# Graph attention in groups that need not begin at a block of nodes: 141 groups with a running maximum become 123 independent ones

## The chip, the cores and the metric

The kernel runs on 1 core of a Trainium2 chip. The metric is device time in microseconds (us), the median of several executions. Before the change it is 1983.31 us, the median of 3 (1980.59 to 1987.41). Engine names: PE = TensorE (with PEld, its weight loads), DVE = VectorE, ACT = ScalarE, POOL = GpSimd, SP = SyncE, which here only issues DMAs.

## The reference, cut to what matters

One layer of graph attention and one mixture of experts. There are 3125 nodes with 256 values each, and 50000 edges with 18 attributes. 16 heads of 8 values for queries and keys, of 16 values for `v`.

```python
q, k, v = split(layernorm(x) @ Wqkv + bqkv)          # 128, 128, 256 columns
qe = q[s] * SCALE + (edge_attr @ Wq_rpe + bq_rpe)     # s = src, t = dst of an edge
ke = k[t]         + (edge_attr @ Wk_rpe + bk_rpe)
compat = einsum('ehd,ehd->eh', qe, ke)
attn = segment_softmax(compat, s)                     # over the edges of one node s
x = x + segment_sum(v[t] * attn, s)
x = x + experts(layernorm(x))                         # top 2 of 8, 256 -> 512 -> 256
```

## The kernel before, in words

**Sort.** The edges are sorted by source node. A histogram (L639, L1349) gives each node's count; each node gets a whole number of rows of 4 edge slots, and a record of every edge (target, source, attributes in parts) is scattered to DRAM, table `sorted_edges` (`rec_dram`), by 392 indirect DMAs on POOL (L535). DVE finds the places (`slots`, `counts`), one batch of 8 columns after the other, two batches (`pair`) in one turn of a loop. Beside it PE, DVE and ACT project the nodes, 25 blocks of 128, and SP stores keys and values as rows of `kv_table` (L405 to L410); the queries stay in SBUF, `q_tab` (`keep_queries`, L1168). Ahead of the sort SP fills all of `sorted_edges` with padding records (47 DMAs, L393).

**Attention.** A group is 128 rows of 4 slots, so 512 slots. Each block of 128 nodes begins a new group, and NG = 141 is the most groups there can be; groups that hold no edge are computed as well. Group g takes these steps: SP loads the records (`load_records`, two DMAs, L423); POOL gathers `kv_table` rows of the 512 targets in 4 indirect DMAs (L553), where a padding slot takes row 0; ACT makes a one-hot matrix of row against node (`onehots`); PE turns it and the attributes (`turn_edges`), and adds up queries and keys in banks 3 and 4 (`queries_keys`: 16 matmuls); ACT copies the keys (`keys`, L1248); DVE multiplies and sums (`products` L826, `scores` L832), takes the row maxima (L838); PE turns them (`turn_scores` L1484); DVE scans forward and back over the 128 rows for the maximum of each node (`maxima`, L849 and L857); PE turns the result (L1493, L1494), DVE subtracts (L867), ACT takes the exponential (L1255), DVE weighs the values (`weighted` L873), and PE adds up each node's rows in fp32 (`segment_sums`, L1507, 8 passes). A node may go on from one group into the next of its block, so the forward scan starts from the last maximum, PE turns how much the maximum grew (`growth`, L1500), ACT makes a factor of it (L1259), and DVE shrinks the block's sums by it and adds the new ones (`shrink` L883, `accumulate` L890) in the SBUF table `acc`.

The order is written out by hand: each engine runs one `step(g)` after the other, in which it works at groups g-1 to g+4. PE: `turn_maxima(g)`, `segment_sums(g-1)`, `growth(g)`, `turn_edges(g+3)`, `turn_scores(g+1)`, `queries_keys(g+2)`. DVE: `maxima(g)`, `shifts(g)`, `products(g+1)`, `shrink(g-1)`, `scores(g+1)`, `row_maxima(g+1)`, `accumulate(g-1)`, `weighted(g)`. Records and gathered rows have RING = 4 buffers. `queries_keys` and `shrink` read the group's block into a register (`value_load`).

**Norms, routing, experts.** After the last group SP loads the small weights and 7 MB of W2, b1 and b2 (L429 to L439). POOL divides the sums and adds them to x (L577, L581), DVE takes two norms and the routing of 5 chunks of 5 blocks, then 57 tiles of 128 rows pass through the experts.

## Time and profile before

| stage | from, to (us) | what paces it |
|---|---|---|
| input, histogram | 0 to 107 | DVE L639 and PE L1349 in turn |
| sort and projection | 107 to 645 | POOL's 392 scatters |
| attention | 645.37 to 1534.9 | 141 groups |
| norms, routing | 1535 to 1670 | DVE, POOL |
| experts, output | 1670 to 1983.5 | PE |

The profiled execution took 1985.22 us; its span is 1983.5 us. The page counts PE 1471.0 us busy (74%), DVE 1349.0 (68%), POOL 1110.1 (56%), ACT 665.9 (34%); the line of slices shows the DMA engines busy to 0.6 in attention and to 0.8 or 0.9 at its end. An engine's share over the whole span says little here, since every stage has its own limit: the reader should take the stage first and in it the steps of one group.

### The profile page before, as it was taken

Reading aid. Unit: us, or ns where it says so; the run is one execution under the profiler, and the core shown is the slowest. Engines: PE = TensorE matmul, PEld = TensorE weight load, DVE = VectorE, ACT = ScalarE, POOL = GpSimd, SP = SyncE. Lnnn points to the kernel's source line nnn. Section 1 sums busy time; section 2 is a strip of 40 time slices with the busy share of each in tenths; the row PEclk is TensorE's granted clock in tenths of the full one; section 3 lists DMA queues with packets and bytes.
Section 4 is the critical chain, followed back from the end, with each engine's and each line's share of the span. In section 5 each row is a group of like instructions: output and inputs, shape, how many; then the busy total and the mean of one; then the engine's idle time right before and its main releaser. Section 6 shows DMA issues by size and latency. Waiting matters only on the chain.

```text
span 1983.5 us, 41129 instructions
## 1 busy us (share of the span) xinstructions
PE 1471.0 (74%) x9029; PEld 1099.1 (55%) x9030; DVE 1349.0 (68%) x4340; ACT 665.9 (34%) x2265; POOL 1110.1 (56%) x1110
## 2 busy tenths in 40 slices
PE   3777777777774788888888888888776243999991
PEld 2565555555553566666666666666555242666660
DVE  8876666666666588888888888888766673444444
ACT  4233232323222444444444444444432111222220
POOL 1067777777777666666666666676552554212210
PEclk9966666666655799999999999999998555999996
DMA  9911111111111666666666666666984422111115
GB/s 262 342 30 33 33 35 33 33 32 37 33 32 37 174 173 175 172 174 170 171 175 173 166 178 173 170 177 170 147 148 81 151 80 94 56 56 58 55 51 205
DMA packets 142323, 235.10 MB, mean 119 GB/s; under 512 B 53045, under 2 KB 99770, under 8 KB 141914
## 3 DMA queue, kind: packets, MB, share of 16 engines
q0 software_dynamic: 53776, 155.75, 29.8%
q1 hardware_dynamic: 88522, 79.06, 13.7%
q8 instruction: 10, 0.16, 0.0%
q14 instruction: 15, 0.12, 0.0%
HBM read 180.79 MB, written 53.92 MB: 118 GB/s over the span
## 4 chain that ended last, share of the span: by engine, by line
PE 30%; issue 20%; DVE 20%; POOL 14%; DMA 7%; ACT 4%; DVEq 3%; ACTq 0%; POOLq 0%; SPq 0%
POOL sorted_edges L535 12%; PE bank L1591 6%; PE bank L1607 5%; PE bank L1477 5%; PE bank L1474 4%; DVE cc L832 4%; PE bank L1471 4%; DMA kv<-kv_table,rec 3%; ACT ke L1248 3%; DVE loB L639 3%; DVEq L879 2%; DMA sorted_edges<-recb,pos 2%; DVE prod L826 2%; PE bank L1484 2%; DVE rowmax L838 2%
## 5 line engine op out<-in xcount | busy, mean ns | idle before, releaser
L553 POOL DMA_INDIRECT kv<-kv_table,rec x564 | 564.6, 1001 | 304.2 <-issue 251.0
L535 POOL DMA_INDIRECT sorted_edges<-recb,pos x392 | 410.1, 1046 | 224.6 <-issue 118.7
L1507 PE MATMUL bank<-wv,ohw 128*128 128x272 f32 x1128 | 301.6, 411 | 1.5 <-DVE wv L873 1.5
L1507 PEld LDWEIGHTS bank<-wv,ohw 128*128 128x128 f32 x1128 | 206.2, 193 | 40.0 <-DVE wv L873 1.6
L1248 ACT ACTIVATE ke<-bank 128x256 f32<-128x256 f32 x282 | 92.9, 381 | 375.1 <-PE bank L1477 375.1
L1471 PE MATMUL bank<-Wrpe,eaT 116*128 116x256 bf16 x564 | 110.7, 278 | 117.6 <-issue 85.2
L596 POOL DMA_INDIRECT expert_results<-yt,dest x57 | 54.4, 955 | 223.9 <-DVE yt L1098 223.9
L873 DVE TENSOR_TENSOR wv<-kv,wv 128x1024 f32<-128x1024 f32 x141 | 173.0, 1227 | 0.0
L1474 PE MATMUL bank<-q_tab,ohT 128*128 x846 | 141.9, 276 | 0.0
L1477 PE MATMUL bank<-kv,identb 128*128 128x256 bf16 x846 | 141.7, 278 | 0.0
L1413 PEld LDWEIGHTS bank<-cnt,loBT 128*128 128x128 f32 x784 | 130.4, 260 | 10.5 <-issue 10.3
L826 DVE TENSOR_TENSOR prod<-bank,ke 128x256 f32<-128x256 f32 x282 | 106.5, 419 | 43.4 <-ACT ke L1248 43.0
L1413 PE MATMUL bank<-cnt,loBT 128*128 128x25 f32 x784 | 134.2, 327 | 1.7 <-issue 1.4
L1591 PE MATMUL bank<-W1s,xtT 128*128 x228 | 115.4, 629 | 15.4 <-issue 8.1
L1471 PEld LDWEIGHTS bank<-Wrpe,eaT 116*128 116x128 bf16 x564 | 44.4, 99 | 147.3 <-issue 142.5
L639 DVE TENSOR_TENSOR loB<-iota,b_f 128x1024 bf16<-128x1024 f32 x98 | 119.3, 1231 | 7.7 <-PE bank L1349 7.7
L1391 PE MATMUL bank<-hiA,loB 128*128 (+1 forms) x392 | 54.4, 196 | 87.0 <-DVE loB L639 86.7
L723 DVE TENSOR_TENSOR eres<-ea_raw,recb 128x144 f32<-128x144 bf16 (+1 forms) x49 | 15.1, 308 | 149.8 <-ACT recb L1184 149.8
L736 DVE SCALAR_TENSOR_TENSOR same<-bank,s_f,lower 128x128 bf16<-128x128 f32 x392 | 109.8, 343 | 0.0
L867 DVE TENSOR_TENSOR diff<-cc,bank 128x64 f32<-128x64 f32 x141 | 31.1, 221 | 114.1 <-PE bank L1494 114.1
L1607 PE MATMUL bank<-W2s,hidT 128*128 x456 | 108.0, 380 | 0.9 <-DVE hidT L1091 0.9
L1086 DVE TENSOR_TENSOR hsum<-bank,b1s 128x512 f32<-128x512 f32 x57 | 39.4, 692 | 97.3 <-PE bank L1591 97.3
(242 smaller groups left out, 3110.5 us busy)
## 6 DMA issues: line engine op xcount, KB each, us to landing
sorted_edges<-padrec SPq DMA_DIRECT2D x47, 366.0 KB
rec<-sorted_edges SPq DMA_DIRECT2D x141, 122.0 KB
kv<-kv_table,rec POOLq DMA_INDIRECT x564
xt<-routed_rows SPq DMA_DIRECT2D x57, 129.0 KB, 2.1
acc<-expert_results SPq DMA_DIRECT2D x5, 1280.0 KB, 6.2
sorted_edges<-recb,pos POOLq DMA_INDIRECT x392, 2.2
W1s<-in_L_ffn_W SPq DMA_DIRECT2D x2, 2048.0 KB, 14.8
W2s<-in_L_ffn_W SPq DMA_DIRECT2D x4, 1024.0 KB, 10.0
```

The costliest lines, as they stand in the source:

```text
L535: nc.gpsimd.indirect_dma_start(rec_dram, bass.IndirectOffsetOnAxis(pos[k][:, j:j + 1], 0), recb[k][:, j, :], None).then_inc(S[f"scat{k}"], 16)
L553: nc.gpsimd.indirect_dma_start(kv[k][:, j, :], None, kv_dram, bass.IndirectOffsetOnAxis(rec[k][:, j, F_T:F_T + 1].bitcast(I32), 0)).then_i ...
L639: return V.tensor_tensor(loB[k][:, :, :], iota[0:EP, None, :].to_broadcast([EP, TB, P]), cols.unsqueeze(2).to_broadcast([EP, TB, P]), ALU. ...
L873: V.tensor_tensor(wv[k % 2][:, :, :, 0:DV], kv[k][:, :, KW:KV].rearrange("p j (h d) -> p j h d", d=DV), wv[k % 2][:, :, :, DV:DVA].to_broa ...
L1248: ins = A.activation(ke[:, 2 * a:2 * a + 2, :], bank[3 + a][:, :].rearrange("p (j c) -> p j c", c=2 * DH)[:, :, DH:2 * DH], ACT.Copy)
L1413: mm = T.matmul(bank[6][0:EP, j * NB:(j + 1) * NB], loBT[k][:, j, 0:EP], cnt[k][:, j, :], start=True, stop=True, skip_group_check=True)
L1471: T.matmul(o[:, j, :], eaT[k % 2][:, (2 * n + j) * P:(2 * n + j + 1) * P], Wrpe[:, :], start=(j == 0), stop=False, skip_group_check=True)
L1474: T.matmul(o[:, :, 0:DH], ohT[k % 2][:, :], q_tab[:, bass.ds(here, 1), a, :].to_broadcast([P, 2, DH]), start=False, stop=False, skip_group ...
L1477: mm = T.matmul(o[:, :, DH:2 * DH], identb[:, :], kv[k][:, pair, 0:KW].bitcast(BF16)[:, :, a * DH:(a + 1) * DH], start=False, stop=(a == P ...
L1507: mm = T.matmul(bank[7][:, 0:AW], oh32[k][:, :], wv[k % 2][:, j, :, :].rearrange("p h d -> p (h d)"), start=(j == 0), stop=(j == G - 1))
L1591: mm = T.matmul(bank[1 + k][:, :], xtT[k][:, a, :], W1s[:, a, bass.ds(ex * HID, HID)], start=(a == 0), stop=(a == KD - 1))
L1607: mm = T.matmul(bank[5 + k][:, 0:DIM], hidT[k][:, m * P:(m + 1) * P], W2s[:, m, bass.ds(ex * DIM, DIM)], start=(m == 0), stop=(m == MH - 1))
```

## The change

Groups are any 128 consecutive rows; a group may begin in the middle of a block or of a node. NG falls to 123. Every group loads its own window of 128 queries, starting at its first node (`node0`), from a new DRAM table `q_table`; it scans and sums by itself and stores its 128 sums to a new DRAM table `node_sums` (row 0, the node that may have begun earlier, to `first_sums`). After the last group the parts of nodes that lie in two or more groups are joined, and the sums come back from DRAM as `acc` in 5 chunks. `shrink`, `accumulate`, `growth`, `factor` and `keep_queries` go, as does the 128 x 6800 memset of `acc` at the start. Rings become 8 deep, the query and key banks two sets, and the orders within a step change. With AHEAD = 5 DVE's `starts(g+5)` (two 128 x 1 operations) waits for all three loads of group g+5. Of the two `step` functions below the first is DVE's, the second PE's; `keep_sums(g)` comes last in ACT's `step(g+1)`.

```diff
-    RING = 4
-    AHEAD = 4
-    NG = (EP * EC + (N + 1) * (G - 1) + NB * (GS - G)) // GS
+    RING = 8
+    AHEAD = 5
+    MOST_ROWS = (E - E % G) // G + 1 + (N - 1) + -(-(EP * EC - E) // G) + (NODES - N - 1)
+    NG = -(-MOST_ROWS // P)
...
+            for b in range(NB + 1):
+                sp.dma_start(sums_dram[b * P:(b + 1) * P, :], zwide[:, :]).then_inc(S["cleared"], 16)
...
+                sp.dma_start(in_parts(q_dram[bass.ds(t * P, P), :]), qkp[:, :, 0:DH]).then_inc(S["kv_stored"], 16)
...
+            def load_group(g):
+                k, i = g % RING, g // RING
                 ge(sp, S["new_ready"], g - RING + 1)
+                ge(sp, S["place_ready"], g - RING + 1)
                 ge(sp, S["tr_ea"], g - RING + 1)
                 ge(sp, S[f"kv_ready{k}"], i * 16 * G)
+                sp.dma_start(rec[k][:, :, :].rearrange("p j r -> p (j r)"), rec_groups[g]).then_inc(S[f"rec_ready{k}"], 16)
+                sp.dma_start(before[k][:, :], rec_before[g][:, B_S:B_S + 1], allow_slow_non_contiguous=True)\
+                    .then_inc(S[f"rec_ready{k}"], 16)
+                ge(sp, S["qk_done"], g - RING + 1)
+                first = sp.value_load(node0_i[0:1, g:g + 1], min_val=0, max_val=NODES - 1)
+                sp.dma_start(qw[k][:, :, :], in_parts(q_dram[bass.ds(first, P), :])).then_inc(S[f"rec_ready{k}"], 16)
+
+            def store_sums(g):
+                first = sp.value_load(node0_i[0:1, g:g + 1], min_val=0, max_val=NODES - 1)
+                sp.wait_ge(S["u_copied"], g + 1)
+                ge(sp, S["u_stored"], 48 * g)
+                sp.dma_start(firsts_dram[g:g + 1, :], sums[g % 2][0:1, :]).then_inc(S["u_stored"], 16)
+                sp.dma_start(sums_dram[bass.ds(first + 1, EVEN), :], sums[g % 2][1:EVEN + 1, :]).then_inc(S["u_stored"], 16)
+                sp.dma_start(sums_dram[bass.ds(first + EVEN + 1, P - EVEN - 1), :], sums[g % 2][EVEN + 1:P, :])\
+                    .then_inc(S["u_stored"], 16)
+
+            for g in range(RING):
+                load_group(g)
+            for g in range(NG):
+                store_sums(g)
+                if g + RING < NG:
+                    load_group(g + RING)
+
+            sp.wait_ge(S["u_stored"], 48 * NG)
+            sp.dma_start(parts2[:, 0, :], firsts_dram[:, :]).then_inc(S["parts_read"], 16)
...
+            sp.wait_ge(S["mend_done"], 16)
+            for c in range(NCH):
+                sp.dma_start(acc[:, c * CB * AW:(c + 1) * CB * AW].rearrange("p (b w) -> p b w", w=AW),
+                             sums_dram[c * CB * P:(c + 1) * CB * P, :].rearrange("(b p) w -> p b w", p=P)).then_inc(S[f"acc_in{c}"], 16)
...
-            V.memset(acc[:, :], 0.0).then_inc(S["init_ready"], 1)
+            V.memset(apart[:, NG:NG + 1], 0.0).then_inc(S["init_ready"], 1)
...
             pair(0)
+            slot_of = tot[:, None, :].to_broadcast([P, NG, NB])
+            first_slot = group_slot[:, :, None].to_broadcast([P, NG, NB])
+            for n, test in enumerate((ALU.is_le, ALU.is_equal)):
+                ge(dve, S["bounds"], 2 * n)
+                V.tensor_tensor(before_it[:, :, :], slot_of, first_slot, test).then_inc(S["bounds"], 1)
+                dve.wait_ge(S["bounds"], 2 * n + 1)
+                V.tensor_reduce(node_count[:, n, :], before_it[:, :, :], AX_X, ALU.add).then_inc(S["bounds"], 1)
             with dve.Fori(1, NB - 1) as i:
...
             def starts(g, k, i):
+                dve.wait_ge(S[f"rec_ready{k}"], 48 * i + 48)
+                ge(dve, S["away_ready"], g - RING + 1)
+                V.tensor_tensor(rel[k][:, :], node0[:, bass.ds(g, 1)], rec[k][:, 0, F_S:F_S + 1], ALU.subtract)\
+                    .then_inc(S["place_ready"], 1)
+                ge(dve, S["tr_s"], g - RING + 1)
+                V.tensor_tensor(new[k][:, 0:1], rec[k][:, 0, F_S:F_S + 1], before[k][:, :], ALU.not_equal).then_inc(S["new_ready"], 1)
...
             def step(g, k, i):
-                maxima(g, k, i)
-                shifts(g, k)
+                forward(g, k)
+                if inner or g + AHEAD < NG:
+                    starts(g + AHEAD, (k + AHEAD) % RING, i + (k + AHEAD) // RING)
+                backward(g, k)
                 if inner or g + 1 < NG:
                     products(g + 1, (k + 1) % RING)
-                    mine = shrink(g - 1, (k - 1) % RING)
+                shifts(g, k)
                 if inner or g + 1 < NG:
                     scores(g + 1, (k + 1) % RING)
                     row_maxima(g + 1, (k + 1) % RING)
-                    accumulate(g - 1, mine)
                 weighted(g, k)
...
+            def keep_sums(g, k):
+                act.wait_ge(S["seg_done"], g + 1)
+                ge(act, S["u_stored"], 48 * (g - 1))
+                A.activation(sums[k % 2][:, :], bank[2][:, 0:AW], ACT.Copy).then_inc(S["u_copied"], 1)
...
             def step(g, k, i):
                 turn_maxima(g, k)
-                    segment_sums(g - 1, (k - 1) % RING)
-                growth(g, k)
                 if inner or g + 3 < NG:
                     turn_edges(g + 3, (k + 3) % RING, i + (k + 3) // RING)
+                if inner or g + 2 < NG:
+                    queries_keys(g + 2, (k + 2) % RING, i + (k + 2) // RING)
                 if inner or g + 1 < NG:
                     turn_scores(g + 1, (k + 1) % RING)
-                if inner or g + 2 < NG:
-                    queries_keys(g + 2, (k + 2) % RING, i + (k + 2) // RING)
+                if inner or g:
+                    segment_sums(g - 1, (k - 1) % RING)
```

The joining at the end: POOL reads each group's stored row 0 place (one indirect DMA), DVE takes six small operations over 16 x 123 maxima and one 123 x 544 product, PE two 123 x 272 fp32 matmuls, DVE a copy, and POOL writes 123 rows back (one indirect DMA).

## Rows read from the trace of the kernel before

**Rows 1.** Engines in stretches: from:to, length, busy us (x instructions), clock, DMA share, GB/s.
```profile
core 0: us, PE busy (x) PEld busy (x) DVE busy (x) ACT busy (x) POOL busy (x), PEclk, DMA share, GB/s
700.00:1390.00 690.00, 573.44 (x3995) 441.77 (x3994) 558.56 (x1599) 303.45 (x1142) 459.27 (x457) 1.00 0.65 172
1412.00:1510.00 98.00, 74.45 (x488) 56.58 (x488) 66.54 (x193) 35.68 (x135) 53.62 (x56) 0.95 0.88 148
1540.00:1560.00 20.00, 0.00 (x0) 0.00 (x0) 12.02 (x24) 1.49 (x2) 14.55 (x6) 0.50 1.03 371
```
**Rows 2.** Groups of instructions by line, 700 to 1390 us: busy us, mean ns, idle before.
```profile
L873 DVE TENSOR_TENSOR wv<-kv,wv 128x1024 f32<-128x1024 f32 x114 | 140.0, 1228 | 0.0
...
L1248 ACT ACTIVATE ke<-bank 128x256 f32<-128x256 f32 x228 | 75.1, 381 | 286.4 <-PE bank L1477 286.4
...
L857 DVE TENSOR_TENSOR_SCAN segm<-pen,fw 16x128 f32<-16x128 f32 x114 | 45.9, 402 | 0.0
...
L1500 PE MATMUL bank<-dT,ohw 128*128 128x16 f32 x228 | 33.2, 221 | 0.0
```
**Rows 3.** Timeline of PE within one step: start, length, what [idle before, releaser].
```profile
1004.32 0.28 PE L1484 MATMUL bank<-ident,rowmax 128*16 128x128 f32 x1 [0.31 <-DVE rowmax L838]
1005.36 0.39 PE L1471 MATMUL bank<-Wrpe,eaT 116*128 116x256 bf16 x2 [0.76 <-issue]
```
**Rows 4.** Timeline of POOL and DVE: the first gather, a held one, two of one group.
```profile
645.37 0.98 POOL L553 DMA_INDIRECT kv<-kv_table,rec  x1 [4.43 <-DMA before<-sorted_edges]
...
678.45 1.22 DVE L873 TENSOR_TENSOR wv<-kv,wv 128x1024 f32<-128x1024 f32 x1
678.63 1.85 POOL L553 DMA_INDIRECT kv<-kv_table,rec  x1 [0.30 <-issue]
...
1001.88 0.94 POOL L553 DMA_INDIRECT kv<-kv_table,rec  x1 [0.30 <-issue]
...
1004.50 0.94 POOL L553 DMA_INDIRECT kv<-kv_table,rec  x1 [0.30 <-issue]
```
**Rows 5.** Timeline after the last group: its sums on PE, the first norm on DVE.
```profile
1531.15 3.76 PE L1507 MATMUL bank<-wv,ohw 128*128 128x272 f32 x8 [1.50 <-DVE wv L873]
...
1549.41 1.73 DVE L946 BATCH_NORM_STATS2 bst<-xs 128x6 f32<-128x256 f32 x5 [5.88 <-POOL xs L581]
```
**Rows 6.** Timeline of SP's issues: two back to back, one after a wait.
```profile
644.11 0.43 SPq L423 DMA_DIRECT2D rec<-sorted_edges  x1
644.58 0.43 SPq L423 DMA_DIRECT2D before<-sorted_edges  x1
...
1008.54 0.33 SPq L423 DMA_DIRECT2D rec<-sorted_edges  x1
```
**Rows 7.** Instructions of L454: SP's register load, min/median/max ns.
```profile
L454 SPq TENSOR_LOAD <-row_i x43: 263/270/284, 1700.5 to 1896.1; - x43
```
**Rows 8.** The chain of waits, around 640 us: start, length, what.
```profile
642.70 1.81 DMA before<-sorted_edges
```
**Rows 9.** DMA queues, 1000 to 1121 us (20 groups): packets, MB, share of 16 engines.
```profile
q0 software_dynamic: 5138, 18.41, 54.6%
q1 hardware_dynamic: 5764, 2.51, 9.5%
```
**Rows 10.** DMA queues, 1397 to 1530 us.
```profile
q0 software_dynamic: 4368, 15.61, 72.1%
```
**Rows 11.** Timeline of DVE and POOL: memset at the start, sort, its end.
```profile
6.29 5.72 DVE L610 MEMSET acc<- 128x6800 f32 x1 [1.48 <-issue]
...
120.08 0.31 DVE L723 TENSOR_TENSOR eres<-ea_raw,recb 128x144 f32<-128x144 bf16 x1 [4.35 <-ACT recb L1184]
...
125.12 0.17 DVE L749 TENSOR_TENSOR pos<-prior,within 128x8 int32<-128x8 f32 x1
...
128.00 0.96 POOL L535 DMA_INDIRECT sorted_edges<-recb,pos  x1 [0.31 <-issue]
...
627.31 3.81 DVE L786 TENSOR_TENSOR hiA<-incl,gid 1x3525 bf16<-1x3525 f32 x1
```

More of the change, by code:

```diff
@@ L149, in gnn_ffn @@
         std = sb("std", [P, NB])
-        gnn = ExitStack()
-        where[0] = gnn
-        q_tab = sb("q_tab", [P, NB, PARTS, DH], BF16)
+        node0 = sb("node0", [P, NG])
+        node0_i = sb("node0_i", [1, NG], I32)
+        node0_col = sb("node0_col", [NG, 1])
+        node0_row = sb("node0_row", [NG, 1], I32)
+        alike = sb("alike", [NG, NG])
+        begins = sb("begins", [H, NG])
+        apart = sb("apart", [H, NG + 1])
+        goes_on = sb("goes_on", [H, NG])
+        no_last = sb("no_last", [H, NG])
+        maxes = sb("maxes", [H, NG, 2])
         sort = ExitStack()
@@ L209, in gnn_ffn @@
         before = [sb(f"before{n}", [P, 1]) for n in range(RING)]
+        qw = [sb(f"qw{n}", [P, PARTS, DH], BF16) for n in range(RING)]
         kv = [sb(f"kv{n}", [P, G, KV]) for n in range(RING)]
+        rel = [sb(f"rel{n}", [P, 1]) for n in range(RING)]
         away = sb("away", [P, P])
@@ L213, in gnn_ffn @@
         oh32 = [sb(f"ohw{n}", [P, P]) for n in range(RING)]
-        new = [sb(f"new{n}", [P, 1], BF16) for n in range(2)]
+        new = [sb(f"new{n}", [P, 1], BF16) for n in range(RING)]
         ohT = [sb(f"ohT{n}", [P, P], BF16) for n in range(2)]
@@ L218, in gnn_ffn @@
         rowmax = [sb(f"rowmax{n}", [P, H]) for n in range(2)]
-        ke = sb("ke", [P, G, DH])
+        ke = [sb(f"ke{n}", [P, G, DH]) for n in range(2)]
         prod = sb("prod", [P, G, DH])
         cc = [sb(f"cc{n}", [P, G, H]) for n in range(2)]
-        fw = [sb(f"fw{n}", [H, P]) for n in range(2)]
-        segm = sb("segm", [H, P])
-        goes_on = sb("goes_on", [H, 1])
-        dbuf = sb("dbuf", [H, P])
-        dT = [sb(f"dT{n}", [P, H]) for n in range(RING)]
-        diff = [sb(f"diff{n}", [P, G, H]) for n in range(RING)]
-        wv = [sb(f"wv{n}", [P, G, H, DVA]) for n in range(2)]
-        fac = [sb(f"fac{n}", [P, H]) for n in range(RING)]
+        fw = sb("fw", [H, P])
+        segm = [sb(f"segm{n}", [H, P]) for n in range(2)]
+        diff = [sb(f"diff{n}", [P, G, H]) for n in range(2)]
+        wv = [sb(f"wv{n}", [P, G, H, DVA]) for n in range(2)]
+        sums = [sb(f"sums{n}", [P, AW]) for n in range(2)]
+        last = sb("last", [H, NG])
+        most = sb("most", [H, NG])
+        mfw = sb("mfw", [H, NG])
+        mall = sb("mall", [H, NG])
+        under = sb("under", [H, 2, NG])
+        share = sb("share", [NG, 2, H])
+        parts2 = sb("parts2", [NG, 2, AW])
+        shared = sb("shared", [NG, 2, AW])
+        whole = sb("whole", [NG, AW])
         attn.close()
-        gnn.close()
         ffn = ExitStack()
@@ L908, in step, with mend @@
                     row_maxima(g + 1, (k + 1) % RING)
-                if inner or g:
-                    accumulate(g - 1, mine)
                 weighted(g, k)
             groups(dve, step)
-            accumulate(NG - 1, shrink(NG - 1, (NG - 1) % RING))
-            dve.wait_ge(S["acc_done"], NG)
+            def mend(ins, count):
+                ins.then_inc(S["mended"], 1)
+                dve.wait_ge(S["mended"], count)
+            dve.wait_ge(S["m_saved"], NG)
+            mend(V.tensor_tensor(last[:, 1:NG], maxes[:, 0:NG - 1, 1], no_last[:, 1:NG], ALU.add), 1)
+            mend(V.tensor_tensor(most[:, :], maxes[:, :, 0], last[:, :], ALU.max), 2)
+            mend(V.tensor_tensor_scan(mfw[:, :], apart[:, 0:NG], most[:, :], LOW, ALU.add, ALU.max), 3)
+            mend(V.tensor_tensor_scan(mall[:, NG - 1::-1], apart[:, NG:0:-1], mfw[:, NG - 1::-1], LOW, ALU.add, ALU.max), 4)
+            mend(V.tensor_tensor(under[:, 0, :], maxes[:, :, 0], mall[:, :], ALU.subtract), 5)
+            mend(V.tensor_tensor(under[:, 1, :], last[:, :], mall[:, :], ALU.subtract), 6)
+            dve.wait_ge(S["mend_exp"], 1)
+            dve.wait_ge(S["parts_read"], 16)
+            dve.wait_ge(S["lasts_read"], 16)
+            mend(V.tensor_tensor(shared[:, :, :].rearrange("p n (h d) -> p (n h) d", d=DVA),
+                                 parts2[:, :, :].rearrange("p n (h d) -> p (n h) d", d=DVA),
+                                 share[:, :, :].rearrange("p n h -> p (n h)").unsqueeze(2).to_broadcast([NG, 2 * H, DVA]), ALU.mult), MEND)
+            dve.wait_ge(S["mend_summed"], 1)
+            V.tensor_copy(whole[:, :], bank[2][0:NG, 0:AW]).then_inc(S["mend_summed"], 1)
+            dve.wait_ge(S["mend_summed"], 2)
             dve.wait_ge(S["ex_small"], 16 * 4)
```

339 lines of the change are left out of this document (163 added, 176 removed).

## The prediction

> **What bounds the kernel now.** I read the line of slices first, then the stretches, and in the longest stage the timelines of each engine. Attention is the stage that the change rebuilds. It lasts from the first gather at 645.37 us [rows 4] to the end of the last sums on PE at 1531.15 + 3.76 = 1534.91 us [rows 5]: 889.5 us for 141 groups. DVE's `weighted` product ran 114 times in 690 us [rows 1, 2], so a step takes 6.05 us. In it PE is busy 573.4/114 = 5.03 us and DVE 4.90 us; no engine is full. PE's order makes a circle: `turn_scores` waits for DVE's row maxima, and `queries_keys` of the next group comes only behind it, after 0.76 us of a register load [rows 3]; then ACT copies, DVE multiplies and reduces, and PE turns again.
>
> The last groups are slower: from 1412 to 1510 us POOL issued 56 gathers, 14 groups, in 98 us, 7.0 us a group, with the DMA engines busy 0.88 instead of 0.65 [rows 1]. A gather packet costs 0.546 x 121 x 16/5138 = 0.206 us in the middle and 0.721 x 133 x 16/4368 = 0.351 us there [rows 9, 10]. These groups hold padding only, every slot of which reads row 0 of `kv_table`. Counting rows in the reference's `src`: before, 123 groups hold edges and 18 do not; after, 13,774 rows fill 107.6 groups, so 108 of 123 hold edges and 15 do not. Check: 123 x 6.05 + 18 x 7.0 = 870; the other 20 us are filling and emptying the pipeline.
>
> **Attention after.** What is a step's length? I take each limit in turn.
>
> PE loses `growth` (33.2/114 = 0.3 us a step [rows 2]) and one small transpose; about 4.6 us is left. The circle through `turn_scores` opens, since `queries_keys` now stands ahead of it and has a second set of banks. DVE loses `shrink`, `accumulate` and three small ones, so it is below 4.2 us.
>
> POOL issues one gather each 0.94 + 0.30 = 1.24 us [rows 4], 5.0 us a group, if nothing holds it. But the gather issued at 678.63, just after the `weighted` product began (678.45 to 679.67), took 1.85 us, 0.91 more [rows 4]. So POOL's limit is between 5.0 and 5.9 us; I take 5.3.
>
> DMA: a group takes (0.546 + 0.095) x 121/20 = 3.9 us of the 16 engines [rows 9]. The query window (96 KB) and the stored sums (136 KB) come on top. At the 371 GB/s of the big weight loads [rows 1] that is 0.6 us, at the price of today's SP loads (0.095 x 121/2.51 = 4.6 us a MB [rows 9]) 1.1 us; I take 0.8, so 4.7 us.
>
> The buffers themselves: this is the limit that I hold for the real one. SP loads group g+8 only behind `store_sums(g)`, and DVE's `starts(g+5)` stands in the middle of `step(g)` and waits for that load to land. Followed round, the circle closes in two steps, with these parts:
> - DVE: `starts` (two operations on one column) 0.2, backward scan 0.4 [rows 2].
> - PE, in its order from `turn_maxima` over `turn_edges`, `queries_keys` and `turn_scores` to `segment_sums`: one step's work, 4.6.
> - ACT copies the sums, 128 x 272; the keys' 128 x 256 takes 0.38 [rows 2], so 0.4; hand-overs along the way 0.3.
> - SP: three stores and two loads are issued ahead of the query window, at 0.47 each [rows 6], 2.35; the window's address is a register load, 0.27 by itself [rows 7] and up to the 0.76 that PE loses with one [rows 3], I take 0.65; SP's waits 0.3.
> - The query window lands. Below: 1.8 us, as a small load did on idle engines [rows 8]. Above: a gather started at 1004.50 with 0.94 on POOL, and SP, which waits for its landing, issues at 1008.54 [rows 4, 6], so 3.1 us for 224 KB in traffic; with the DMA engines fuller, 4. I take 2.8.
>
> Sum 12.0 us for two steps, 6.0 us a step: as long as today, by another circle. Each us of landing time is worth half a us a step. The ends of the landing time give 5.5 and 6.6.
>
> The 15 groups of padding: 0.88 x 7.0 = 6.2 us of the DMA engines today [rows 1], 7.0 with the added 0.8; between 7.0 and 7.9 us a group, I take 7.4. Total 108 x 6.0 + 15 x 7.4 + 20 = 779 us, 110 us less. So the gain is 18 fewer groups and nothing per group.
>
> **The end.** From the end of the last sums to the first norm on DVE it takes 1549.41 - 1534.91 = 14.5 us now [rows 5]. After: copy 0.5; three issues and landing 3.4; POOL's gather of the stored rows and, later, its write back, 4.0 each as above; DVE's product of 544 values a partition 0.65 (1.23 for 1024 [rows 2]); PE's 4 passes at 3.76/8 = 0.47 [rows 5] 1.9; DVE's copy 0.5: 15 us. Only then may SP issue the five loads of `acc`. Ahead of them in its queue stand the 7 MB of weights, which fill the DMA engines for 20 us [rows 1]. They start some 6 us after the last sums and end at 26.5; the first 0.7 MB chunk is there at about 30.5, denominators, division and addition (today's 5.9 us on POOL [rows 5]) end at 37.5. That is 23 us more. Were the weights not in the way it would be some 12 more; were both in each other's way, 30.
>
> **The sort.** The `acc` memset, 5.72 us [rows 11], stands ahead of DVE's whole histogram and goes, with three small operations: 6.3 us earlier. The bounds are new: two comparisons and two reductions of 123 x 25 values after `pair(0)`. L786 took 3.81 us for 3525 values [rows 11], so 3.3 each, 13 in all. DVE had 4.35 us idle there, and its next places were ready at 125.3 while POOL took them at 128.0 [rows 11], which leaves 6 us in which POOL stands. Net 0, between -4 and +4. 26 stores of zeros and a third store per tile run on SP, whose DMAs are idle most of the sort; the `gle` comparison and its reduction go, ahead of the last scatter anyway. If that cover were gone, the third store would cost DVE under 1 us a tile.
>
> **Sum.** 1985.2 - 110 + 23 + 0 = 1898 us against the profiled execution, which is 2 us above the median: 1895 us.
>
> **A rule that speaks against it.** The row: a gather packet keeps a DMA engine 0.206 us, today's SP loads 0.095 x 121 x 16/5764 = 0.032 us a packet [rows 9]. The query window has 8 rows for each engine. If each waits for one gather packet, it lands 1.7 to 1.9 us later than on idle engines, in 1.8 + 0.3 + 1.8 = 3.9 us. The circle is then 13.1 us, a step 6.55, attention 108 x 6.55 + 111 + 20 = 838 us, the time 1955. The Trainium skill (DMA: Bandwidth & Descriptors, Queues, rings and completion order) says that a DMA engine takes its queues in turn, a packet of each. By that rule this is what happens whenever gathers are under way; they are for 0.55 of the time, which is why I keep 2.8.
>
> **The rivals.**
> 1. Landing is quick or the ring deep enough, and POOL's gathers are the limit: 5.0 to 5.7 us a step. At 5.3: 572 + 111 + 20 = 703 us, the time 1820. For it: eight buffers instead of four, and POOL's 5.0 us a group is the largest work of any engine after the change. Against: `starts(g+5)` leaves only three steps of those eight. Chance 0.23.
> 2. The queues' turns, as above: 6.3 to 6.8 us, 1928 to 1982, at 1955. Chance 0.16.
> 3. Slower than before: the loads come late in every group because the DMA engines are full (4.7 us of work a group at the least, plus writes to DRAM). Break-even is where attention is only 23 us shorter: (866 - 131)/108 = 6.8 us a step, a landing time of 4.4 us. At 5.0 it is 7.1: 767 + 115 + 20 = 902 us, the time 2019. For it: the gathers in the tail, at a DMA share of 0.88. Against: 0.65 in the middle now, and 4.7/6.0 = 0.78 at the step that I forecast. Chance 0.09.
> 4. The split into windows does not do what it says, and as many steps remain: NG is 123 by its formula, so I give it 0.01.
>
> My forecast, a circle through SP of 5.7 to 6.3 us a step, has 0.51: 1863 to 1928 us. The range for 8 in 10 is 1825 to 1965: it takes in my case, most of the second rival and the slower half of the first. A change of 0.3% (6 us) is what a measurement of this kernel can tell. Faster by more: 0.51 + 0.23 + 0.16 = 0.90; of the other 0.10, 0.02 lies within it and 0.08 is slower.
>
> **What would show it.** The step: DVE L873's successor 123 times, at 6.0 us in the middle; idle time of DVE ahead of `starts` put down to the DMA of `qw`, and of SP ahead of the stores to ACT's copy. If rival 1 holds, POOL's gathers stand 0.30 us apart throughout. If rival 2 or 3, landing times above 3.5 us and a DMA share over 0.85. The tail has 15 groups at over 7 us, and between the last sums and the first norm there are 37 us with SP's weights in them. The first scatter comes at about 101 us, with one stall of some 6 us after the second batch. I am wrong if `starts` never waits, or if the stage's end moves by less than 70 or more than 190 us.

## The result and the profile after

The changed kernel takes 2021.43 us, the median of 4 runs (2011.03 to 2024.63), beside 1984.78 us for the kernel before: a ratio of 1.0178, 95% interval 1.0135 to 1.022. It is slower by 1.8%. The forecast was 1895 us with a range of 1825 to 1965: wrong in sign, and outside the range.

The profiled execution took 2011.03 us with a span of 2009.2, 10 us under the median; its parts are compared with those of the profile before (1985.22 us). The boundaries are read at the first gather, at the copy of the last sums and at the first norm.

| part | forecast | measured |
|---|---|---|
| first gather | 645.4, no shift | 654.9, +9.5 |
| attention, first gather to last sums | 779 | 880.2 (889.5 before, -9.3) |
| last sums to first norm | 37.5 | 38.0 (14.5 before, +23.5) |
| first norm to the end | no shift | +2.1 |

1985.2 + 9.5 - 9.3 + 23.5 + 2.1 = 2011.0, which is the whole of it. Two parts came out as forecast or nearly: the end, and (inside the first line) the first scatter, at 100.1 instead of 107.3 us. The 110 us of attention did not come: the last sums end at 1535.0, where they ended at 1534.91 before [rows 5].

The stretches of the kernel after, which answer to [rows 1]: from:to, length, busy us (x instructions) of PE, PEld, DVE, ACT and POOL, granted clock, DMA share, GB/s. Behind them the `weighted` product, the successor of L873 in [rows 2], in the first stretch and from 1420 to 1500 us, where the groups are padding: min/median/max ns, first and last start.
```profile
700.00:1390.00 690.00, 528.87 (x3150) 395.89 (x3149) 370.74 (x988) 301.41 (x1083) 430.96 (x399) 0.88 0.68 185
1412.00:1500.00 88.00, 60.75 (x355) 45.15 (x354) 40.68 (x107) 33.23 (x121) 46.28 (x43) 0.82 0.79 153
```
```profile
L932 DVE TENSOR_TENSOR wv<-kv,wv x98: 1210/1215/1260, 707.2 to 1381.9; 128x1024 f32<-128x1024 f32 x98
...
L932 DVE TENSOR_TENSOR wv<-kv,wv x10: 1212/1214/1264, 1424.3 to 1497.7; 128x1024 f32<-128x1024 f32 x10
```
98 products in 690 us are 7.04 us a step (6.05 before, 6.0 forecast; from the first to the last of them it is 6.96); in the padding groups it is (1497.7 - 1424.3)/9 = 8.2 us (7.0 before, 7.4 forecast). Every engine is less busy than before and the DMA engines hardly more (0.68 against 0.65): the stage is filled with waiting. Note the granted clock, 0.88 where it was 1.00.

Who waits, 700 to 1390 us: engine, line, releaser, us in total, times, longest:
```profile
DVE rel L890 <- DMA qw<-q_table: 199.7, 66, 4.8
...
PE bank L1561 <- DVE segm L922: 160.0, 63, 4.2
POOL kv L604 <- DMA qw<-q_table: 154.0, 54, 4.4
```
DVE's `starts` (L890) stands for the landing of the query window in two steps of three, and PE and POOL stand behind it. One turn of that circle, from the timeline (start, length, what, idle before):
```profile
1000.16 0.16 DVE L890 TENSOR_TENSOR rel<-node,rec 128x1 f32<-128x1 f32 x1 [3.21 <-DMA qw<-q_table]
...
1000.33 0.41 DVE L922 TENSOR_TENSOR_SCAN segm<-pen,fw 16x128 f32<-16x128 f32 x1
...
1000.88 0.20 PE L1561 MATMUL bank<-ident,segm 16*128 16x16 f32 x1 [2.60 <-DVE segm L922]
...
1004.43 2.77 PE L1568 MATMUL bank<-wv,ohw 128*128 128x272 f32 x8
...
1007.31 0.40 ACT L1323 ACTIVATE sums<-bank 128x272 f32<-128x272 f32 x1 [2.11 <-PE bank L1568]
...
1007.74 0.27 SPq L466 DMA_DIRECT2D first_sums<-sums  x1
...
1009.74 2.00 PE L1568 MATMUL bank<-wv,ohw 128*128 128x272 f32 x8
...
1011.03 0.35 SPq L459 DMA_DIRECT2D qw<-q_table  x1
...
1014.87 0.16 DVE L890 TENSOR_TENSOR rel<-node,rec 128x1 f32<-128x1 f32 x1 [4.46 <-DMA qw<-q_table]
```
This turn takes 14.71 us for two steps. From `starts` to SP's first store it is 7.58 us (forecast 5.9), from there to the issue of the window 3.29 (forecast 3.3), and 3.84 until `starts` goes on (forecast 2.8). The next two turns take 14.00 and 14.23. The circle is the forecast one; two of its parts are longer.

Why is the first part 1.7 us longer? The same eight matmuls, L1568, take 2.77 us in this step and 2.00 in the next. Stretches inside the turn, columns as above (the granted clock is the third number from the right):
```profile
1002.55:1007.10 4.55, 4.55 (x19) 3.25 (x16) 2.69 (x7) 1.71 (x7) 3.56 (x3) 0.62 0.65 183
1007.10:1011.75 4.65, 4.64 (x33) 3.57 (x32) 2.62 (x5) 3.04 (x11) 3.84 (x3) 1.00 0.75 185
```
PE idles 2.60 us, works 1.7 us at the full clock of 2.4 GHz, and then runs 4.55 us at 0.62 of it, partly at 1.2 GHz. That work is in the circle.

The turn shown is one of the longer ones. From 700 to 1390 us `starts` waits for more than 1.5 us 53 times, and each time such a turn begins. In 16 of them PE kept the full clock until the sums were done, and from `starts` to SP's first store it took 5.90 to 5.96 us: the forecast 5.9. In the other 37 PE's part ran at a granted clock of 0.67 on average, and it took 7.1 to 8.9 us. Here is one of each: PE's first matmul of the step, its matmuls of the sums, and the stretches (the granted clock again third from the right).
```profile
1058.46 0.20 PE L1561 MATMUL bank<-ident,segm 16*128 16x16 f32 x1 [2.47 <-DVE segm L922]
...
1061.12 2.00 PE L1568 MATMUL bank<-wv,ohw 128*128 128x272 f32 x8
...
1071.15 0.26 PE L1561 MATMUL bank<-ident,segm 16*128 16x16 f32 x1 [2.47 <-DVE segm L922]
...
1075.87 2.89 PE L1568 MATMUL bank<-wv,ohw 128*128 128x272 f32 x8
```
```profile
1058.00:1063.00 5.00, 4.51 (x32) 3.57 (x32) 3.50 (x8) 2.68 (x10) 4.09 (x4) 1.00 0.67 170
1070.40:1079.00 8.60, 7.85 (x34) 5.53 (x34) 4.90 (x16) 2.85 (x11) 6.61 (x7) 0.60 0.67 183
```
The idle time ahead is 2.47 us in both, so it does not decide alone which turn runs slowly; over all, it was 1.0 to 2.6 us ahead of the 16 and 2.5 to 4.2 us ahead of the 37. What else decides stays open.

On average over 52 turns (of the 53, those whose next `starts` lies in the stretch too) the three parts are 7.4, 3.4 and 3.15 us, 13.9 in all, against 5.9, 3.3 and 2.8 of the forecast. So 1.5 of the 1.9 us too much lie in the part with PE's work, and 0.35 in the landing, of which the turn shown has an uncommonly long one.

**Ahead of attention.** The four bounds operations took 3.35 us each (forecast 3.3); the two comparisons held two scatters, which took 3.62 and 3.95 us, and POOL waited 1.14 us for the places behind them. From the first scatter to the fourth batch it was 39.5 us instead of 31.4, a loss of 8 us where I had forecast 6. The rest of the delay came later, in the steady loop. A scatter is held when DVE's one-hot comparison (L695) begins just ahead of it. After:
```profile
308.68 1.22 DVE L695 TENSOR_TENSOR loB<-iota,b_f 128x1024 bf16<-128x1024 f32 x1
...
308.84 1.89 POOL L589 DMA_INDIRECT sorted_edges<-recb,pos  x1 [0.30 <-issue]
...
319.71 1.22 DVE L695 TENSOR_TENSOR loB<-iota,b_f 128x1024 bf16<-128x1024 f32 x1
...
319.87 1.89 POOL L589 DMA_INDIRECT sorted_edges<-recb,pos  x1 [0.30 <-issue]
```
Before, in a batch without a held scatter:
```profile
315.90 0.99 POOL L535 DMA_INDIRECT sorted_edges<-recb,pos  x1 [0.30 <-issue]
315.98 1.22 DVE L639 TENSOR_TENSOR loB<-iota,b_f 128x1024 bf16<-128x1024 f32 x1
```
There the scatter began 0.08 us ahead of the comparison and took 0.99 us. Scatters of over 1.5 us stand in 30 of the 49 batches before and in 46 after, and from the fourth batch to the last the batches are 10.87 us apart before and 11.09 after. The change removes an ACT copy of 8 elements (L1180, 0.1 us) in each batch, and the comparison comes earlier by that. The Trainium skill (SBUF — State Buffer, SBUF: two separate sides) says that a DVE operation with two inputs in SBUF and a GpSimd instruction that reads SBUF lock a shared pair of ports for a whole instruction, and whichever begins first gets it; these rows agree, with 0.93 us as the price for the second.

**The end.** Timeline of the kernel after, which answers to [rows 5]:
```profile
1548.89 1.44 POOL L613 DMA_INDIRECT node_sums<-whole,node_row  x1 [9.29 <-DVE whole L977]
1551.30 0.45 SPq L490 DMA_DIRECT2D b2s<-in_L_ffn_b  x1
1561.45 4.67 SPq L493 DMA_DIRECT2D acc<-node_sums  x5
...
1573.04 1.73 DVE L1008 BATCH_NORM_STATS2 bst<-xs 128x6 f32<-128x256 f32 x5
```
The write back of the joined rows is seen 12.6 us after its start, and the loads of the sums go out behind it.

### The profile page after: what moved, and what is told of

Its sections match the earlier page's. It is cut to its first block and busy times, and to the rows that moved or that the text cites. A ratio compares the mean times of both kernels' runs of the same rounds, so it can differ in the third digit from the quotient of the medians.

```text
span 2009.2 us, 36009 instructions
## 1 busy us (share of the span) xinstructions
PE 1415.3 (70%) x8040; PEld 1044.8 (52%) x8041; DVE 1125.4 (56%) x3625; ACT 651.1 (32%) x2135; POOL 1092.1 (54%) x1040
## 5 line engine op out<-in xcount | busy, mean ns | idle before, releaser
L604 POOL DMA_INDIRECT kv<-kv_table,rec x492 | 529.2, 1076 | 333.1 <-DMA qw<-q_table 202.1
L1568 PE MATMUL bank<-wv,ohw 128*128 128x272 f32 x984 | 263.0, 413 | 1.0 <-ACT sums L1323 1.0
L1568 PEld LDWEIGHTS bank<-wv,ohw 128*128 128x128 f32 x984 | 191.5, 206 | 39.8 <-issue 1.5
L1561 PE MATMUL bank<-ident,segm 16*128 16x16 f32 x123 | 27.9, 227 | 202.8 <-DVE segm L922 202.8
L890 DVE TENSOR_TENSOR rel<-node,rec 128x1 f32<-128x1 f32 x123 | 18.2, 148 | 261.3 <-DMA qw<-q_table 261.0
L1544 PE MATMUL bank<-qw,ohT 128*128 128x256 bf16 x738 | 150.8, 322 | 0.0
L932 DVE TENSOR_TENSOR wv<-kv,wv 128x1024 f32<-128x1024 f32 x123 | 149.9, 1219 | 0.4 <-ACT wv L1315 0.4
L1561 PEld LDWEIGHTS bank<-ident,segm 16*128 16x128 f32 x123 | 17.6, 143 | 249.9 <-issue 217.6
L695 DVE TENSOR_TENSOR loB<-iota,b_f 128x1024 bf16<-128x1024 f32 x98 | 118.4, 1221 | 7.6 <-PE bank L1417 7.6
L916 DVE TENSOR_TENSOR_SCAN fw<-pen,bank 16x128 f32<-16x128 f32 x123 | 50.1, 407 | 114.4 <-PE bank L1554 114.2
L1315 ACT ACTIVATE wv<-diff 128x64 f32<-128x64 f32 x123 | 38.7, 314 | 216.5 <-DVE diff L927 173.1
```

Source lines behind the costliest of these rows:

```text
L604: nc.gpsimd.indirect_dma_start(kv[k][:, j, :], None, kv_dram, bass.IndirectOffsetOnAxis(rec[k][:, j, F_T:F_T + 1].bitcast(I32), 0)).then_i ...
L695: return V.tensor_tensor(loB[k][:, :, :], iota[0:EP, None, :].to_broadcast([EP, TB, P]), cols.unsqueeze(2).to_broadcast([EP, TB, P]), ALU. ...
L932: V.tensor_tensor(wv[k % 2][:, :, :, 0:DV], kv[k][:, :, KW:KV].rearrange("p j (h d) -> p j h d", d=DV), wv[k % 2][:, :, :, DV:DVA].to_broa ...
L1544: T.matmul(o[:, :, 0:DH], ohT[k % 2][:, :], qw[k][:, a:a + 1, :].to_broadcast([P, 2, DH]), start=False, stop=False, skip_group_check=True)
L1568: mm = T.matmul(bank[2][:, 0:AW], oh32[k][:, :], wv[k % 2][:, j, :, :].rearrange("p h d -> p (h d)"), start=(j == 0), stop=(j == G - 1))
```

## The experiments

All are edits of the kernel after, but for the one of the kernel before. Each was timed beside runs of the kernel before on the same chip, whose medians lay between 1983.3 and 1989.4 us; the distances to the kernel after compare medians and carry a shift of up to 5 us by that.

**e1: starts four groups ahead.**
```diff
-    AHEAD = 5
+    AHEAD = 4
```


> One number changed in the kernel after: the starts (L890) are worked out 4 groups ahead instead of 5, so a query window has one step more to land. Circle theory (the ring of eight buffers closes in two steps of 7.04 us, 14.7 us in one turn read at 1000.16): the same chain now closes in three steps, 14.7/3 = 4.9 us plus the step's own hand-overs, so another limit decides, GpSimd's gathers at 5.3 to 5.9 us: attention 880 -> 720 to 760 us, time 1865 to 1905 us. DMA theory (share 0.67, the transfers as a whole set the step): steps stay at 7.0 us, time 2000 to 2030 us. Clock theory (PE's own work at a lower granted clock sets the step): no change either.

Measured: 1860.49 us (1855.14 to 1866.9), ratio 0.9334 (0.9296 to 0.9371). One number takes 161 us from the kernel after. In the profile (waits, 700 to 1240 us):
```profile
POOL kv L604 <- issue: 115.0, 377, 0.3
```
```profile
L932 DVE TENSOR_TENSOR wv<-kv,wv x53: 1214/1215/1247, 700.6 to 993.5; 128x1024 f32<-128x1024 f32 x53
```
L890 no longer waits in this stretch. POOL has 377 gaps of at most 0.3 us between gathers and hardly anything else to wait for: it is the limit now. The step is (993.5 - 700.6)/52 = 5.6 us, a gather takes 1.096 us on average (the held ones among them) and 4 x (1.10 + 0.30) = 5.6. The granted clock is back at 0.99, and the DMA share is 0.80. So neither DMA as a whole nor PE set the step of the kernel after; the circle did.

**e2: loads ahead of stores.**
```diff
             for g in range(NG):
-                store_sums(g)
                 if g + RING < NG:
                     load_group(g + RING)
+                store_sums(g)
```


> SyncE issues the loads of group g+8 ahead of the stores of the sums of group g, instead of behind them. Circle theory: SyncE's wait for the copied sums (idle 147 us in 800 to 1200) and the three store issues (1.4 us) leave the circle; what is left begins one step earlier at the end of queries_keys, so it closes in three steps, and the step falls to 5.3 to 5.9 us: 1865 to 1905 us, like e1 or a little below. DMA or clock theory: 2000 to 2030 us. If stores delayed by 2.3 us held the copy of the sums two groups on (ACT's keep_sums), the step would stay over 6.5 us.

Measured: 1865.81 us (1849.36 to 1867.07), ratio 0.9342 (0.9287 to 0.9397), the same as e1. The circle can be opened at either end: the consumer one step later, or the producer out from behind another wait in its queue.

**e3: a semaphore of its own for the query window.**
```diff
-                sp.dma_start(qw[k]...).then_inc(S[f"rec_ready{k}"], 16)
+                sp.dma_start(qw[k]...).then_inc(<a semaphore that only queries_keys waits for>, 16)
```


> The query window signals a semaphore of its own, which only PE's queries_keys waits for; the starts (L890), the turn of the edges and the gathers wait for the records alone. Circle theory: the records are issued 1.4 to 2 us ahead of the window (behind it lie one issue, the register load of 0.65 us and a wait) and land in 3.2 us, so the circle of two steps shortens from 14.7 to some 12.8 us: 6.4 us a step, and with the higher clock that less idle time brings 6.0: time 1900 to 1945 us. If the landing of the window were only a label and the records landed last too: above 1990. DMA theory: 2000 to 2030 us.

Measured: 1970.49 us (1957.93 to 1976.06), ratio 0.9883 (0.9828 to 0.9939): 51 us faster than the kernel after, half of what I expected. Timeline of e3:
```profile
1004.10 0.43 SPq L457 DMA_DIRECT2D before<-sorted_edges  x1
...
1005.51 0.35 SPq L461 DMA_DIRECT2D qw<-q_table  x1
...
1007.62 0.16 DVE L892 TENSOR_TENSOR rel<-node,rec 128x1 f32<-128x1 f32 x1 [2.78 <-DMA before<-sorted_edges]
```
The wait moved to the load issued 1.4 us earlier, and `starts` goes on 3.5 us after its issue. The next turn is 13.5 us (1007.62 to 1021.15), and the clock stays at 0.88. Over the turns from 700 to 1390 us `starts` goes on 4.0 us after the issue of `before`, where it was 3.15 us after that of the window: of the 1.4 us between the two loads only 0.5 are gained, and the average turn is 13.4 us. Why `before`, 0.5 KB, lands so late stays open.

**e4: two more register loads** in SP's queue ahead of the window.
```diff
                 first = sp.value_load(node0_i[0:1, g:g + 1], min_val=0, max_val=NODES - 1)
+                first = sp.value_load(node0_i[0:1, g:g + 1], min_val=0, max_val=NODES - 1)
+                first = sp.value_load(node0_i[0:1, g:g + 1], min_val=0, max_val=NODES - 1)
```


> The register load of SyncE ahead of the query window is done three times instead of once: 2 x 0.65 = 1.3 us more on SyncE a group, nothing else. Circle theory: the circle grows from 14.7 to 16.0 us, 0.65 us a step, 115 steps: +75 us, 2085 to 2100 us. DMA, GpSimd or clock theory: SyncE has room (it waits 147 us of the 400 between 800 and 1200 for the sums), so 2010 to 2035 us.

Measured: 2065.1 us (2061.65 to 2067.89), ratio 1.0364 (1.0324 to 1.0404): +44 us, where I expected +75. From the issue of `before` to that of the window, start to start, it is 2.48 us instead of 1.37, so two loads cost 1.1 us and not 1.3. The average turn is 14.9 us instead of 13.9: SP's part is 1.2 us longer and the part ahead of it 0.5, but the window is waited for 0.6 us less (2.5 instead of 3.15). SP is in the circle; I had taken the rest of the turn as unchanged.

**e5: narrow gathers.** They leave out 1024 of the 1792 bytes of a row, and what they fetch are queries, so the results are not those of the layer; the rest of `kv` is set to 0.5 once.
```diff
-                        kv[k][:, j, :], None, kv_dram,
+                        kv[k][:, j, 0:KW], None, q_dram,
```


> Work left out: the gathers of L604 fetch 768 bytes a row (out of the table of queries) instead of 1792, so keys and values are not the right ones; as many instructions, packets per row and waits as before. It tells the two parts of the circle's excess apart: landing (3.8 us against my 2.8) and TensorE's part. If the landing of the query window is long because the gathers' bytes fill the DMA engines, it falls to some 2 us and the circle to 12.9 us, 6.4 us a step, 1950 to 1965 us; if it is long for another reason (the number of descriptors), the window lands as late as now and the time stays at 2010 to 2030 us. If the transfers as a whole set the step, it falls below 5.6 us, under 1880 us.

Measured: 1943.2 us (1937.0 to 1943.65), ratio 0.9785 (0.9754 to 0.9815). Queues from 900 to 1100 us in the kernel after (packets, MB, share of the 16 engines; then issues with KB each and median us to landing):
```profile
q0 software_dynamic: 7184, 25.76, 47.3%
...
qw<-q_table SPq DMA_DIRECT2D x29, 96.0 KB, 2.7
```
and in e5:
```profile
q0 software_dynamic: 6105, 12.50, 23.7%
...
qw<-q_table SPq DMA_DIRECT2D x31, 96.0 KB, 2.0
```
A gather packet keeps an engine 0.473 x 200 x 16/7184 = 0.211 us in the kernel after and 0.124 us in e5. The step is 690/107 = 6.45 us, as expected (6.4). On average `starts` goes on 2.5 us after the window's issue instead of 3.15, the part ahead of SP's stores takes 7.15 us instead of 7.4, and the turn 13.0 instead of 13.9. So the gathers' bytes lengthen the landing, by 0.7 us a turn. And with a landing below my 2.8 us the step is still 0.45 us above my 6.0, so the landing is not what the forecast failed by.

**e6: two more ACT copies in the sort** (`extra` is read by nobody).
```diff
                 A.activation(recb[k][:, :, F_S:F_S + 1]..., s_f[:, bass.ds(i * TB, TB)], ACT.Copy)
+                for n in range(2):
+                    A.activation(extra[k][:, n, :], b_f[:, bass.ds(i * TB, TB)], ACT.Copy)
```


> Two more ACT copies of 8 elements (0.1 us each, into a buffer that nobody reads) behind L1244 in every batch of the sort, nothing else. In the kernel after, VectorE's loB (L695) starts 0.16 us before a scatter and holds it 1.9 us in every batch; in the kernel before, with one copy more (L1180), it started 0.08 us behind one in every second batch (315.90 and 315.98), which then was not held. Theory of the phase: loB starts 0.2 us later, behind the scatter's start; the held scatter goes from most batches, 0.93 us of 11.03 each, if nothing else holds the batch: 49 batches, -20 to -45 us, last scatter at 605 to 628 instead of 648, time 1975 to 2000 us. Rival: a longer path through ACT makes a batch longer or leaves it: 2018 to 2030 us.

Measured: 1989.79 us (1980.89 to 1994.27), ratio 1.002 (1.0002 to 1.0037), 32 us faster than the kernel after. Scatters from 100 to 650 us, first the kernel after, then e6 (busy us, mean ns, idle before):
```profile
L589 POOL DMA_INDIRECT sorted_edges<-recb,pos x392 | 424.3, 1082 | 217.6 <-issue 122.9 <-DVE pos L798 94.3 <-DMA q_table<-qkp 0.3
```
```profile
L590 POOL DMA_INDIRECT sorted_edges<-recb,pos x392 | 393.3, 1003 | 217.7 <-issue 116.2 <-DVE pos L799 101.2 <-DMA q_table<-qkp 0.3
```
and in the timeline of e6:
```profile
308.79 0.96 POOL L590 DMA_INDIRECT sorted_edges<-recb,pos  x1 [0.30 <-issue]
308.83 1.22 DVE L696 TENSOR_TENSOR loB<-iota,b_f 128x1024 bf16<-128x1024 f32 x1
```
The scatter now begins 0.04 us ahead of the comparison and is not held. But for the two batches with the bounds, held scatters are left in 4 batches. The first gather comes at 624.0 instead of 654.9 us. More work on ACT, 31 us less on the path.

**e7: e1, and the sums' loads ahead of W2, b1 and b2** in SP's queue.
```diff
             sp.dma_start(br_s[:, :], ...)
+            sp.wait_ge(S["mend_done"], 16)
+            for c in range(NCH):
+                sp.dma_start(acc[...], sums_dram[...]).then_inc(S[f"acc_in{c}"], 16)
             for m in range(MH):
                 sp.dma_start(W2s[:, m, :]..., ...)
             sp.dma_start(b1s[:, :], ...)
             sp.dma_start(b2s[:, :], ...)
-            sp.wait_ge(S["mend_done"], 16)
-            for c in range(NCH):
-                sp.dma_start(acc[...], sums_dram[...]).then_inc(S[f"acc_in{c}"], 16)
```


> e1 with one more edit: SyncE waits for the mended rows and issues the five loads of the sums ahead of the loads of W2, b1 and b2 instead of behind them. If the mended row lands late because the weights fill the DMA engines (issued 1548.9, seen at about 1561 in the kernel after), the stretch from the last sums to the first norm falls from 38.0 to 25 to 28 us and the time lies 10 to 13 us under e1: 1848 to 1851 us. If the write back is slow by itself: no difference to e1 (within 3 us). If the weights then come too late for the experts: above e1.

Measured: 1844.26 us (1843.09 to 1846.76), ratio 0.9299 (0.9274 to 0.9324), 16 us under e1. The edit is only half of that: from the copy of the last sums to the first norm e7 has 1374.5 to 1405.0, 30.5 us, and e1 1390.9 to 1429.0, 38.1 us. The write back is seen after 5.4 us instead of 12.6:
```profile
1387.76 1.43 POOL L613 DMA_INDIRECT node_sums<-whole,node_row  x1 [8.71 <-DVE whole L977]
1393.15 5.08 SPq L486 DMA_DIRECT2D acc<-node_sums  x5
```
The other 8 us lie in attention, whose instructions are the same in both (719 us against 735). The executions of e1 alone span 12 us, those of e7 4 us; where the 8 us come from stays open.

**e8: e1, and spread padding targets.**
```diff
+            nc.gpsimd.iota(padrec[:, :, F_T:F_T + 1].bitcast(I32), [[P, PADG], [0, 1]], base=0, channel_multiplier=1)
```


> e1 with one more edit: the target row of a padding record is p + 128 j instead of 0, so that gathers of padding read different rows of the key and value table. If row 0 is a hot spot, the groups made of padding alone (8.3 us each in the kernel after) take 6 us or less like the others, 15 x 1 to 2 us, and the groups with edges (some tenth of whose slots are padding) gain up to 0.2 us: 10 to 40 us under e1, 1820 to 1850 us. If the padding groups are slow for another reason: within 4 us of e1.

Measured: 1807.49 us (1799.75 to 1821.82), ratio 0.9134 (0.9079 to 0.9188), 53 us under e1, more than the upper end of what I expected. From 1250 us on, first e1, then e8:
```profile
L932 DVE TENSOR_TENSOR wv<-kv,wv x20: 1212/1215/1225, 1249.7 to 1386.4; 128x1024 f32<-128x1024 f32 x20
```
```profile
L933 DVE TENSOR_TENSOR wv<-kv,wv x14: 1214/1214/1226, 1252.6 to 1318.2; 128x1024 f32<-128x1024 f32 x14
```
That is 7.2 us a group against 5.05. The groups with edges gain as well: 5.36 us a step from 700 to 1000 instead of 5.63.

**e12: the spread alone**, the diff of e8 on the kernel after, the circle closed.

> The kernel after with the spread padding targets alone; the circle is left closed. Circle theory: the step in the middle stays at 7.0 us but for a shorter landing (3.8 us with the hot row; at 3.3 us the step is 6.8), and the padding groups go from 8.3 to 7 us or less: -20 to -45 us, 1975 to 2000 us. If the hot row was what closed the circle (as in e8, where it gave 53 us): the step falls under 6.3 us and the time under 1940.

Measured: 2000.11 us (1984.69 to 2007.42), ratio 1.0079 (1.0056 to 1.0101), 21 us under the kernel after. In the middle there are still 98 products in 690 us, and the padding groups go from 8.2 to 7.1 us, the pace of the circle. From 1412 to 1490 us a gather packet keeps an engine 0.337 us in the kernel after (64.5% of 16 engines for 2389 packets) and 0.212 us in e12 (47.9% for 2818), the same as in the middle. So the slow packets in the tail, seen already before [rows 9, 10], come from all of them reading one row. The same edit is worth 21 us in a closed circle and 53 in an open one.

**e9: filler for TensorE.**
```diff
             def step(g, k, i):
+                pe.wait_ge(S["pen_ready"], g + 3)
+                for n in range(8):
+                    T.matmul(bank[0][:, 256:512], identb[:, :], identb[:, None, :].to_broadcast([P, 2, P]), ...)
                 turn_maxima(g, k)
```


> The kernel after with 8 more matmuls of 256 columns (some 1.2 us at the full clock, by 0.49 us for three in L1544) in each step, ahead of TensorE's wait for the backward scan (L1561); their results are not read. In the kernel after the granted clock is 0.62 in 1002.55 to 1007.10, behind TensorE's idle 2.60 us, and 1.00 in the same stretch one step later: 1.7 us more for the same matmuls in one turn of 14.7 us. Clock theory (idle time of TensorE lengthens its next step): the filler shortens the idle time, the granted clock in 700 to 1390 rises from 0.88 to over 0.95, and the turn changes by 1.2 - 1.7 = -0.5 us: 1985 to 2005 us. If the lower clock is not in the circle: +1.2 us a turn, 0.6 us a step: 2075 to 2095 us with the clock risen. If the idle time that is left (1.4 to 2.6 us) lowers the clock as before: 2075 to 2095 with the clock at 0.88.

Measured: 1996.31 us (1994.15 to 2001.77), ratio 1.0077 (1.0054 to 1.01). With 800 more matmuls in the stretch the kernel is 25 us faster than without. 700 to 1390 us of e9:
```profile
700.00:1390.00 690.00, 588.61 (x4015) 460.44 (x4013) 377.41 (x1005) 308.47 (x1101) 440.92 (x406) 0.94 0.70 188
```
The granted clock is 0.94 instead of 0.88, and the sums' matmuls (L1568) take 395 ns each instead of 414. Among the turns that begin with a wait of over 1.5 us, 26 of 52 have their PE part at the full clock instead of 16 of 53; the part up to SP's first store is 6.7 us on average instead of 7.4. The wait for the window grew by 0.5 us, to 3.7, so the turn is only 0.2 us shorter; why it grew stays open. The clock rose less than I expected, but the time fell into the range of the clock theory. The lower clock is in the circle.

**e10: the kernel before with the spread and one more copy** in each batch.
```diff
+            nc.gpsimd.iota(padrec[:, :, F_T:F_T + 1].bitcast(I32), [[P, PADG], [0, 1]], base=0, channel_multiplier=1)
...
+                A.activation(extra[k][:, :], b_f[:, bass.ds(i * TB, TB)], ACT.Copy)
```


> The kernel before with the two edits that have nothing to do with the change: padding records with targets p + 128 j, and one more ACT copy of 0.1 us in each batch of the sort (it has one more than the kernel after as it is). Theory: the held scatter goes from every second batch that still has one, first gather at 624 to 632 instead of 645.4; the attention's padding groups (7.0 us, 18 of them) take 6.05 us, -17 us, and the groups with edges stay at 6.05, as another limit holds them: 1940 to 1955 us. If the groups with edges are held by the hot row too: below 1925. If both stalls belong to the changed kernel alone: 1980 to 1988.

Measured: 1944.26 us (1943.79 to 1949.68), ratio 0.9814 (0.9792 to 0.9837). The first gather comes at 625.3 instead of 645.4; the step in the middle is unchanged (115 products in 690 us), and the padding groups take (1490.6 - 1419.9)/12 = 5.9 us instead of 7.0, which for 18 of them is 20 us. Held scatters are left in 4 batches instead of 30. Both stalls were in the kernel before as well; the change made the first one more frequent and needs neither.

**e11: all together**, the diffs of e1, e2, e7, e8 and e6.

> The kernel after with AHEAD 4, the loads of group g+8 ahead of the stores of group g, the sums' loads ahead of the weights, the spread padding targets and the two ACT copies in the sort. If the gains add: e8's 1807 - 31 (e6) - 8 (stretch behind the last sums, 42.3 to 34.8 us in e7) = 1768 us; the loads' order adds nothing, since the circle is open already (e1 and e2 gave the same). Range 1755 to 1780. If one of the gains was another's (both shift when the gathers collide): above 1785.

Measured: 1772.8 us (1769.6 to 1776.25), ratio 0.8935 (0.8915 to 0.8956). The gains add. Against e10, which has the two edits that the change does not need, it is 171 us or 8.8% faster. That is the value of the new grouping once its circle is open; as delivered it cost 1.8%.

## Why the prediction was wrong

**The limit was named rightly.** I held the circle through SP and the query window for the one that decides. The traced turn, e1, e2 and e4 show it; so do the waits that I named beforehand.

**Its length was mis-sized, mostly in one term.** The step of the prediction that failed is "one step's work, 4.6" of PE. The 16 turns at the full clock show that this term, DVE's 0.6 and the 0.7 of ACT and hand-overs were right for that clock: 5.90 to 5.96 us for 5.9. The other 37 took 8.0 us on average, at a granted clock of 0.67, and the mean is 7.4. I had taken 4.6 from a kernel in which PE's idle times are 0.3 to 0.8 us [rows 3]. In this circle they are 1.0 to 4.2 us, and the mean granted clock is 0.88 instead of 1.00; filler in the idle time raises it and shortens this part (e9). SP's 3.3 was right, at 3.4.

The landing is the smaller error: 3.15 us on average, where I had 2.8. The second rival had 3.9, which only the longest reach, such as the 3.84 us of the turn shown. There the window is issued at 1011.03, a quarter of a us behind a gather (POOL, 1010.76). Behind that 3.9 stood the rule of the Trainium skill (DMA: Bandwidth & Descriptors, Queues, rings and completion order) that a DMA engine takes its queues in turn, a packet of each. The runs agree with the difference that it makes and not with the sum: in e5 a gather packet is 0.087 us shorter, which for 8 rows is an estimate of 0.7 us, and the average fell by 0.7, from 3.15 to 2.5 us.

**The third rival had the right price under the wrong reason.** It gave break-even at 6.8 us a step and 2019 us at 7.1; measured were 7.0 us and 2021 us. But it needed a landing of 5.0 us, and so I gave it 0.09. The number is luck. With the measured landing alone my sum gives 6.2 us a step, with the longer PE part alone 6.75, just below break-even; with both, and SP's 0.1, it is 6.95. My range for the step varied the landing alone.

**The first rival** (POOL at 5.3 us, 1820 us) is what holds once the circle is open: 5.6 us in e1, 5.4 with the spread (e8). I had seen that `starts(g+5)` leaves only three of eight buffers, and did not ask what the time would be at another number.

**The sort** was to come out at 0, between -4 and +4, and came out at +9.5. The earlier start (7.1 us) held, and the bounds cost 8 us net instead of 6. The missing term is the removed copy, which I costed at nothing. The kernel after with one copy back was not run; but with the copy, before, scatters are held in 30 of 49 batches, without it in 46, and with one or two more in a few (e10, e6), where 0.2 us on ACT decides over 31 us.

**The end** came out at 38.0 for 37.5, though its parts shifted: the write back is seen after 12.6 us, where I had 4, so SP issues the loads of the sums only 26.4 us after the last sums, about when I had the transfers of the weights end (26.5). So 38 us came about by another path than mine, in part by luck: through the write back, which the weights delay (5.4 us without them, e7). Putting them first saves 7.6 us (e7), not the 12 that I named.

**The padding groups** cost 8.2 instead of 7.4: the circle again (7.1 in e12), with a later landing on top. Behind them the last four steps, whose groups were all loaded, took 3.1 to 4.5 us each, which gives some 17 us back.

## What to carry to other kernels

Where a ring of buffers is refilled by a queue that also waits for the consumer's results, write the circle down as a sum and ask in how many steps it closes, then change that number by one on paper: here one step of distance was worth 161 us, and no engine's busy time showed it. In such a sum price every part under the idle times that the circle itself creates (here TensorE's work at the lower clock), and vary all of the parts together. Before an edit is called free, see whether it moves a DVE operation past the start of a GpSimd DMA, and give padding indices different rows.
